# Four chained graph layers on one core: the rows x2 and y kept as two tables, and the row statistics of layer 3 placed ahead of its additions

## The chip, the cores and the metric

The kernel runs on one core of a Trainium2 chip. The metric is the device time of one execution in microseconds (us).

## The reference, cut to what matters

There are N = 100,000 nodes with rows of F = 128 floats, and E = 25,000 edges (src, dst). Four layers each compute `h = relu(layernorm(x))` and add a graph function of h to x. What the change touches is the end of this chain:

```
x2 = x + layer0 + layer1                      # rows of two layers, already summed
h  = relu(layernorm(x2))
z  = (1 + eps) * h + segment_sum(h[dst], src) # layer 2
a  = relu(batchnorm(z @ w1 + b1))             # y below is z @ w1
x3 = x2 + relu(batchnorm(a @ w2 + b2))
h  = relu(layernorm(x3))
out = x3 + segment_sum(edge_weight[:, None] * (h @ W)[dst], src)   # layer 3
```

Both batch norms need the mean and variance of every column over all 100,000 rows. So x2 and y of every node must be stored before x3 of any node can be made, and layer 3 needs x3 of the row at the other end of every edge.

## The kernel before, in words

All five engines run programs written out by hand with semaphores. An edge step handles J = 2 tiles of 127 edges (NS = 99 steps); a dense step handles 256 rows in the first dense passes (ND = 391 steps) and 512 rows in the last two (ND4 = 196 steps). `steps_at(k, r, lag, n)` says that an engine in its iteration k works on step k - lag; all parts of an engine's program follow each other in the order in which they are emitted, and an engine waits in that order. `by_group` hands each partition a run of consecutive rows.

The two row tables lie interleaved in one array `xy_d`: node n has its x2 row (512 B) and right behind it its y row (512 B). `node_xy` sees both as one row of 1 KB; `x2_rows` and `y_rows` see one half of it.

The stages that the change touches, in the order in which they run:

- **Dense pass 1** (`dense1_*`, L552 to L647), beside the sort of the edges: makes the rows after layer 0 for nodes without special treatment and stores them from `X2Z`, 256 KB for a step, of which half are zeros for the y row (L567).
- **Layer 1's edges** (`l1_*`, L1616 to L1771): scatters corrected x2 rows into the table (L1708). The index is twice the node number.
- **Layer 2's edges** (`l2_*`, L1812 to L1957) beside **dense pass 2** (`dense2_*`, L650 to L739): GpSimd gathers for each edge the x2 row of the other end into `G` and of its own end into `XE` (L1872, L1874); the own x2 row and the own y go into the fourth and third quarter of `edge_d` (L1884, L1888). Dense pass 2 reads x2 rows (L657) and writes y rows (L662). What is left of dense pass 2 then runs alone.
- **Replacing y rows** (`replace_y_rows`, L1967): 198 scatters put the y of nodes with edges into the table.
- **Statistics pass** (the block from L2082): for all y rows a transpose (L2156), `relu(bn(.))` on ScalarE (L2142), the product with w2 (L2164) and column statistics on VectorE (L2122). SyncE loads the y rows into four buffers `yb` (L2091, 256 KB each). Beside it GpSimd gathers x2 and y of the other end of every edge, 1 KB a row, into `GXY` (L2107), and SyncE stores them into the first half of `edge_d` (L2096).
- **Last stage** (the block from L2476). Each iteration has one edge step of layer 3 and two dense steps (`half_step`). `go` emits for every engine: first edge part, dense step, second edge part, dense step. A dense step loads x2 and y of 512 rows together into `XYB` (L2188, 512 KB, eight buffers, issued three dense steps ahead of use), transposes y (L2237), does ScalarE's L2206, the product (L2244), ScalarE's L2213, transposes back into `bank[2]` (L2252), adds x2 on VectorE (L2224) and stores (L2193). There is only one `bank[2]`: the transposes of a dense step wait for the previous dense step's L2224 (`p_x.at(s - 1)`).
- An edge step loads `EDGE` (L2344, 512 KB), transposes (L2414), product (L2421), transposes back (L2441, into `E2`), then VectorE adds x2 (L2322 and L2323), takes the row statistics (L2329, L2334), ScalarE takes a root (L2376), VectorE makes the messages and the selection matrix (L2296 to L2315), TensorE sums them (L2384, L2386, two halves), ScalarE carries a row to the next tile (L2396), VectorE copies (L2285), TensorE multiplies (L2433), VectorE adds (L2288), GpSimd scatters into the output (L2455).

VectorE's order in an iteration k of the last stage, before: first part `l3_dve_rows` with messages of step k-7, additions of step k-5, statistics of step k-6; dense step; second part `l3_dve_sums` with the copy of step k-8 and the addition of step k-9; dense step. TensorE's: first half of the sums of k-8, transposes of `EDGE` for k-3, product for k-4; dense step; second half of the sums of k-8, product of k-9, transposes L2441 of k-5; dense step.

Of the kernel before, what the change touches and what calls it, by code (L numbers as in the profile page):

```python
# [5 lines left out]
F = 128  # L6
HID = 256
HEADS, HD = 8, 16
J = 2
# [94 lines left out]
def gnn_kernel(nc, N, E, d, out):  # L104
# [34 lines left out]
    xy_d = dram("xy_d", [2 * N, F])  # L139
    node_xy = xy_d.rearrange("(n c) f -> n (c f)", c=2)  # L140
    x2_rows, y_rows = node_xy[:, 0:F], node_xy[:, F:2 * F]
# [18 lines left out]
    with top:  # L160
# [353 lines left out]
        zeroed = sig("zeroed")  # L514
# [16 lines left out]
        X2Z = sb("X2Z", [128, 4, J, 2 * F], fp32, edge_mem)  # L531
# [12 lines left out]
        x2_groups = by_group(x2_rows, J)  # L544
        xy_groups = by_group(node_xy, J)
        y_groups = by_group(y_rows, J)
# [5 lines left out]
        def dense1_sp(sp):  # L552
            def emit(k, r):
# [6 lines left out]
                for s, b in steps_at(k, r, 4, ND):  # L560
                    P = rows_in(s)
                    sp.wait_ge(d_x1.sem, d_x1.at(s))
                    sp.sem_inc(sp_fence, 1)
                    if isinstance(s, int) and s == 0:
                        sp.wait_ge(zeroed.sem, 1)
                        sp.sem_inc(sp_fence, 1)
                    sp.dma_start(group(xy_groups, s, NF), X2Z[0:P, b, :, :]).then_inc(x_out.sem(b), 16)  # L567
            return emit

        def dense1_dve(dve):  # L570
            if not dense_at[0]:
                dve.memset(X2Z[:, :, :, F:2 * F], 0.0).then_inc(zeroed.sem, 1)

            def emit(k, r):
# [13 lines left out]
                for s, b in steps_at(k, r, 3, ND):  # L588
# [3 lines left out]
                    dve.tensor_tensor(X2Z[0:P, b, :, 0:F], dX[0:P, b, :, :],  # L592
# [3 lines left out]
                    dve.tensor_tensor(X2Z[0:P, b, :, 0:F], X2Z[0:P, b, :, 0:F],  # L596
# [1019 lines left out]
        def l1_dve(dve):  # L1616
            def emit(k, r):
                for s, b in steps_at(k, r, 7, NS):
                    sums_ready(dve, s)
                    dve.wait_ge(fetched2.sem(b), fetched2.at(s, b))  # L1620
                    if begun(s - 4):
# [12 lines left out]
                    dve.tensor_scalar(idx2[:, b, :], by_d.key_s[:, bass.ds(J * s, J)], 2, None, ALU.mult) \  # L1634
                        .then_inc(idx_ready2.sem, 1)
# [57 lines left out]
        def l1_pool(pool):  # L1693
            def emit(k, r):
# [7 lines left out]
                for s, b in steps_at(k, r, 8, NS):  # L1702
# [4 lines left out]
                    for j in range(J):  # L1707
                        pool.indirect_dma_start(  # L1708
                            xy_d, bass.IndirectOffsetOnAxis(ap=idx2[:, b, j:j + 1], axis=0), OUT[:, b, j, :], None,
                            bounds_check=2 * N - 1, oob_is_err=False).then_inc(scattered.sem(b), 16)  # L1710
# [94 lines left out]
        idx_ready.open(2), stored.open(1), stored2.open(1), fetched.open(1), gathered.open(2 * J), ln_made.open(4), rooted.open(1), ln2_made.open(5), rooted2.open(1), h2_made.open(1), turned.open(1)  # L1805
# [6 lines left out]
        def l2_dve(dve):  # L1812
            def emit(k, r):
# [13 lines left out]
                for s, b in steps_at(k, r, 0, NS):  # L1827
                    if begun(s - UNROLL):
                        dve.wait_ge(gathered.sem(b), gathered.at(s - UNROLL, b))
                    dve.sem_inc(dve_fence, 1)  # L1830
                    dve.tensor_scalar(idx[:, b, :], by_s.other[:, bass.ds(J * s, J)], 2, None, ALU.mult) \
                        .then_inc(idx_ready.sem, 1)
                    dve.tensor_scalar(idx2[:, b, :], by_s.key_g[:, bass.ds(J * s, J)], 2, None, ALU.mult) \
                        .then_inc(idx_ready.sem, 1)
# [23 lines left out]
        def l2_pool(pool):  # L1858
            def emit(k, r):
                for s, b in steps_at(k, r, 1, NS):  # L1860
# [11 lines left out]
                    gather(pool, xy_d, s, b, G)  # L1872
                    for j in range(J):
                        pool.indirect_dma_start(XE[:, b, j, 0:F], None, xy_d,  # L1874
# [92 lines left out]
        def replace_y_rows(rows_v, buf):  # L1967

            idx_ready.open(1), fetched.open(1), scattered.open(J)
            with nc.Block() as block:  # L1970
# [12 lines left out]
                def _(dve):  # L1983
                    def emit(k, r):
                        for s, b in steps_at(k, r, 0, NS):
                            if begun(s - 4):
# [3 lines left out]
                            dve.tensor_scalar(idx[:, b, :], by_s.key_s[:, bass.ds(J * s, J)], 2, 1, ALU.mult, ALU.add) \  # L1990
                                .then_inc(idx_ready.sem, 1)
# [3 lines left out]
                def _(pool):  # L1995
                    def emit(k, r):
                        for s, b in steps_at(k, r, 0, NS):
# [4 lines left out]
                            for j in range(J):  # L2002
                                pool.indirect_dma_start(  # L2003
                                    xy_d, bass.IndirectOffsetOnAxis(ap=idx[:, b, j:j + 1], axis=0),
                                    buf[:, b, j, :], None, bounds_check=2 * N - 1, oob_is_err=False) \
# [51 lines left out]
        y4, xy4 = by_group(y_rows, J4), by_group(node_xy, J4)  # L2057
# [463 lines left out]
```

## Time and profile before

| | |
|---|---|
| median of 3 runs | 7529.42 us (7528.66 to 7542.52) |
| the profiled execution, its own time | 7537.8 us |
| its span | 7536.1 us |
| busy share of the span | TensorE 65%, VectorE 69%, ScalarE 47%, GpSimd 39% |
| moved by DMA | 956.79 MB, 127 GB/s over the span |

The table's shares are averages over stages that have different limits; the rows further down go by stage. The profiled execution took 1.7 us more than its span, and 8.4 us more than the median of the runs.

### The profile page before, as it was taken

What the parts mean: (1) busy time and instruction counts of PE and PEld (TensorE: products, weight loads), DVE (VectorE), ACT (ScalarE), POOL (GpSimd) and SP (SyncE); (2) the same over time, 40 slices, a digit from 0 to 9 for tenths busy, and PEclk for the clock granted to TensorE, in tenths of its full rate; (3) what the DMA queues carried; (4) which work ended last, traced back from release to release, by engine and by line L of the source; (5) the groups of instructions that cost most, each with busy time, mean ns of one, the idle gap of its engine ahead of it and who ended that gap; (6) DMA issues with size and microseconds to landing.
All of it is one profiled execution on the core that took longest, in us unless ns stands there. A gap on an engine that the chain in (4) does not pass through costs nothing. (4 is left out here: it accounts for less than half of the span.)

```text
span 7536.1 us, 152550 instructions
## 1 busy us (share of the span) xinstructions
PE 4926.0 (65%) x22056; PEld 3259.4 (43%) x22056; DVE 5201.3 (69%) x21692; ACT 3559.2 (47%) x8853; POOL 2909.6 (39%) x2985
## 2 busy tenths in 40 slices
PE   6777677762338886776555545555888812988887
PEld 3555344541116665555333324344444401445554
DVE  7888788874546666887888857777888822445555
ACT  2555244542323334554555545555555501455554
POOL 1222167226766662222555544443000066522222
PEclk9999999995559999999555556666555556999999
DMA  1333143334446664444344454444333335998886
GB/s 59 109 109 109 53 94 99 110 99 95 99 94 109 112 112 105 111 110 106 93 96 98 98 82 108 108 109 106 94 93 94 93 93 160 332 301 277 276 275 199
DMA packets 1183866, 956.79 MB, mean 127 GB/s; under 512 B 186423, under 2 KB 1023249, under 8 KB 1183636
## 3 DMA queue, kind: packets, MB, share of 16 engines
q1 hardware_dynamic: 1085556, 816.38, 38.2%
q0 software_dynamic: 98080, 138.27, 8.6%
q14 instruction: 199, 1.63, 0.1%
q8 instruction: 31, 0.51, 0.0%
HBM read 584.14 MB, written 375.80 MB: 127 GB/s over the span
## 5 line engine op out<-in xcount | busy, mean ns | idle before, releaser
L509 ACT ACTIVATE dense_mem<-dense_mem,dnm,drs 128x128 f32<-128x128 f32 x1564 | 686.6, 486 | 532.3 <-DVE dnm L494 532.3
L823 PE MATMUL bank<-M,S 128*128 128x128 f32 (+2 forms) x1584 | 538.9, 437 | 557.6 <-DVE OUT L1176 321.1
L1097 POOL DMA_INDIRECT sorted_d<-row,place_i x392 | 376.8, 961 | 901.3 <-DVE place_i L1065 836.3
L737 PE MATMUL bank<-dense_mem,w 128*128 128x256 f32 (+1 forms) x782 | 469.0, 702 | 378.8 <-DVE dense_mem L677 363.7
L823 PEld LDWEIGHTS bank<-M,S 128*128 128x128 f32 x1584 | 359.7, 274 | 780.1 <-issue 455.4
L504 ACT ACTIVATE drs<-dmv,ln_eps 128x2 f32<-128x2 f32 (+1 forms) x782 | 230.1, 294 | 807.0 <-DVE dmv L482 800.0
L799 POOL DMA_INDIRECT G<-in_x_dram,idx x396 | 373.5, 943 | 574.3 <-DVE XE L1460 455.2
L799 POOL DMA_INDIRECT G<-a_d,idx x396 | 401.8, 1015 | 403.4 <-issue 327.1
L2003 POOL DMA_INDIRECT xy_d<-OUT,idx x198 | 194.7, 983 | 907.5 <-DMA OUT<-edge_d 855.0
L835 ACT ACTIVATE M<-bank 1x128 f32<-1x128 f32 (+2 forms) x788 | 209.2, 265 | 706.4 <-PE bank L823 451.3
L1087 PE MATMUL bank<-hot,ident 128*128 128x512 f16 x776 | 236.0, 386 | 374.0 <-DVE place L1057 374.0
L477 DVE BATCH_NORM_STATS2 dst<-dense_mem 128x6 f32<-128x128 f32 x1564 | 376.3, 282 | 143.1 <-issue 124.7
L2455 POOL DMA_INDIRECT out_dram<-X,key_s_by_src x198 | 196.9, 995 | 677.4 <-DVE X L2288 311.8
L645 PE MATMUL bank<-dense_mem,w1r 128*128 128x256 f32 x1564 | 422.5, 393 | 14.0 <-DVE dense_mem L585 9.7
L636 PE MATMUL bank<-w2lr,dense_mem 128*128 128x128 f32 x3128 | 423.2, 279 | 0.9 <-ACT dense_mem L615 0.8
L737 PEld LDWEIGHTS bank<-dense_mem,w 128*128 128x128 f32 x782 | 192.0, 305 | 525.0 <-DVE dense_mem L677 525.0
L636 PEld LDWEIGHTS bank<-w2lr,dense_mem 128*128 128x128 f32 x3128 | 382.5, 193 | 6.2 <-ACT dense_mem L615 1.5
L1296 ACT ACTIVATE hid<-bank,b 128x256 f32<-128x256 f32 x396 | 166.2, 471 | 398.1 <-PE bank L1257 398.1
L615 ACT ACTIVATE dense_mem<-bank,b 128x256 f32<-128x256 f32 (+1 forms) x782 | 325.4, 466 | 53.1 <-PE bank L645 43.3
L799 POOL DMA_INDIRECT G<-xy_d,idx x198 | 186.7, 943 | 421.5 <-issue 378.4
L721 PE MATMUL bank<-ident,dense_mem 128*128 128x128 f32 (+1 forms) x782 | 250.6, 421 | 140.2 <-ACT dense_mem L509 138.5
L2156 PE MATMUL bank<-ident,dense_mem 128*128 128x128 f32 (+1 forms) x784 | 125.4, 284 | 314.9 <-DMA dense_mem<-xy_d 302.3
(277 smaller groups left out, 14545.8 us busy)
## 6 DMA issues: line engine op xcount, KB each, us to landing
xy_d<-X2Z SPq DMA_DIRECT2D x390, 256.0 KB, 2.2
XYB<-xy_d SPq DMA_DIRECT2D x195, 512.0 KB
KQ<-keys_dst SPq DMA_DIRECT2D x396, 128.0 KB
EDGE<-edge_d SPq DMA_DIRECT2D x99, 512.0 KB
dense_mem<-in_x_dram SPq DMA_DIRECT2D x390, 128.0 KB
dense_mem<-xy_d SPq DMA_DIRECT2D x390, 128.0 KB
xy_d<-dense_mem SPq DMA_DIRECT2D x390, 128.0 KB
dense_mem<-xy_d SPq DMA_DIRECT2D x195, 256.0 KB
```

Source lines behind the costliest of these rows:

```text
L477: last = dve.bn_stats(st[0:P, j, :], X[0:P, j, :])
L504: act.activation(rs[0:P, :], mv[0:P, :, 1], ACT.Sqrt, bias=ln_eps[0:P, :]).then_inc(rooted.sem, 1)
L509: last = act.activation(dest[0:P, j, :], X[0:P, j, :], ACT.Relu, bias=nm[0:P, j:j + 1], scale=rs[0:P, j:j + 1])
L615: act.activation(dhid[:, b % 2, m, 0:J * P], bank[1][:, m * W:m * W + J * P], ACT.Relu, bias=b1[:, m:m + 1]).then_inc(d_hid_sb.sem, 1)
L636: last = pe.matmul(bank[2][0:P, j * F:(j + 1) * F], dhid[:, b % 2, m, j * P:(j + 1) * P], w2lr[:, m, F:2 * F], start=(m == 0), stop=(m == 1))
L645: pe.matmul(bank[1][:, m * W:m * W + J * P], w1r[:, m * 128:(m + 1) * 128], dhT[:, b % 2, 0:J * P], start=True, stop=True).then_inc(d_hid. ...
L721: last = pe.transpose(bank[0][:, j * P:(j + 1) * P], dh[0:P, b % 2, j, :], ident[0:P, 0:P])
L737: pe.matmul(bank[1][:, 0:J * P], w1[:, :], dhT[:, b % 2, 0:J * P], start=True, stop=True) \
L799: pool.indirect_dma_start(buf[:, b, j, :], None, table, bass.IndirectOffsetOnAxis(ap=idx[:, b, j:j + 1], axis=0)) \
L823: pe.matmul(SS4[:, j, 0:width], S[:, b % 2, j, :], M[:, b % 2, j, 0:width], start=True, stop=True) \
L1087: last = pe.matmul(bank[4 + b % 2][:, :], ident16[:, :], hot[:, u, :], start=False, stop=True, skip_group_check=True)
L1097: pool.indirect_dma_start(out_rows, bass.IndirectOffsetOnAxis(ap=place_i[:, b, :], axis=0), row[:, b, :], None) \
```

## The change

The interleaved table becomes two, `x2_d` and `y_d`, each with rows of 512 B. What follows from this: dense pass 1 stores x2 alone from `dOut` (128 KB for a step instead of 256 KB, no zeros); gathers and scatters use the node number itself as index (a copy instead of a multiplication on VectorE); dense pass 2 reads and writes 1 KB runs for each partition instead of pairs of 512 B. Layer 2 also stores the x2 rows of `G` into the first quarter of `edge_d`; the statistics pass then gathers and stores y rows only. The last stage loads y and x2 with two DMAs of 256 KB, into `YB` (free once transposed) and `X2B` (free once added), and VectorE waits for the second one itself.

Apart from that, VectorE's additions of layer 3 (step k-5) move from the first part, ahead of the statistics, to the end of the second part; the statistics of step k-6 now follow the messages directly.

```diff
@@ -136,9 +136,8 @@
     edge_d = dram("edge_d", [C, 4 * F])
-    xy_d = dram("xy_d", [2 * N, F])
-    node_xy = xy_d.rearrange("(n c) f -> n (c f)", c=2)
-    x2_rows, y_rows = node_xy[:, 0:F], node_xy[:, F:2 * F]
+    x2_d = dram("x2_d", [N, F])
+    y_d = dram("y_d", [N, F])
     keys_dst = dram("keys_dst", [T, 128])
...
@@ -561,16 +557,10 @@
                     sp.sem_inc(sp_fence, 1)
-                    if isinstance(s, int) and s == 0:
-                        sp.wait_ge(zeroed.sem, 1)
-                        sp.sem_inc(sp_fence, 1)
-                    sp.dma_start(group(xy_groups, s, NF), X2Z[0:P, b, :, :]).then_inc(x_out.sem(b), 16)
+                    sp.dma_start(group(x2_groups, s, NF), dOut[0:P, b, :, :]).then_inc(x_out.sem(b), 16)
             return emit
...
         def dense1_dve(dve):
-            if not dense_at[0]:
-                dve.memset(X2Z[:, :, :, F:2 * F], 0.0).then_inc(zeroed.sem, 1)
-
             def emit(k, r):
...
@@ -589,11 +579,11 @@
                         dve.wait_ge(x_out.sem(b), x_out.at(s - 4, b))
-                    dve.tensor_tensor(X2Z[0:P, b, :, 0:F], dX[0:P, b, :, :],
+                    dve.tensor_tensor(dOut[0:P, b, :, :], dX[0:P, b, :, :],
                                       b2[0:P, :].unsqueeze(1).to_broadcast([P, J, F]), ALU.add).then_inc(d_x1.sem, 1)
...
                     dve.wait_ge(d_prod.sem, d_prod.at(s))
-                    dve.tensor_tensor(X2Z[0:P, b, :, 0:F], X2Z[0:P, b, :, 0:F],
+                    dve.tensor_tensor(dOut[0:P, b, :, :], dOut[0:P, b, :, :],
                                       bank[2][0:P, 0:W].rearrange("p (j f) -> p j f", j=J), ALU.add) \
...
@@ -1828,10 +1817,8 @@
                     dve.sem_inc(dve_fence, 1)
-                    dve.tensor_scalar(idx[:, b, :], by_s.other[:, bass.ds(J * s, J)], 2, None, ALU.mult) \
-                        .then_inc(idx_ready.sem, 1)
-                    dve.tensor_scalar(idx2[:, b, :], by_s.key_g[:, bass.ds(J * s, J)], 2, None, ALU.mult) \
-                        .then_inc(idx_ready.sem, 1)
+                    dve.tensor_copy(idx[:, b, :], by_s.other[:, bass.ds(J * s, J)]).then_inc(idx_ready.sem, 1)
+                    dve.tensor_copy(idx2[:, b, :], by_s.key_g[:, bass.ds(J * s, J)]).then_inc(idx_ready.sem, 1)
                 for s, b in steps_at(k, r, 3, NS):
...
@@ -1882,6 +1869,7 @@
                     sp.dma_start(own_v[s][:, :, 0:F], XE[:, b, :, 0:F]).then_inc(stored.sem(b), 16)
+                    sp.dma_start(edge_v[s][:, :, 0:F], G[:, b]).then_inc(stored.sem(b), 16)
                 for s, b in steps_at(k, r, 8, NS):
...
@@ -2093,7 +2079,7 @@
                             sp.sem_inc(sp_fence, 1)
-                            sp.dma_start(edge_v[s][:, :, 0:2 * F], GXY[:, s % GD, :, :]).then_inc(stored.sem(s), 16)
+                            sp.dma_start(edge_v[s][:, :, F:2 * F], G[:, s % GD, :, :]).then_inc(stored.sem(s), 16)
                     for s in range(NS - GD, NS):
...
@@ -2105,7 +2091,7 @@
                             pool.indirect_dma_start(
-                                GXY[:, s % GD, j, :], None, node_xy,
+                                G[:, s % GD, j, :], None, y_d,
                                 bass.IndirectOffsetOnAxis(ap=by_s.other[:, J * s + j:J * s + j + 1], axis=0)) \
...
@@ -2173,19 +2159,26 @@
         ND8 = 8
-        xy_in = Slots(y_in.sems + x_in.sems).open(1)
-        xy_in.base = y_in.base + x_in.base
+        y4_in = Slots(y_in.sems + stored2.sems).open(1)
+        y4_in.base = y_in.base + stored2.base
+        x4_in = Slots(x_in.sems + stored.sems).open(1)
+        x4_in.base = x_in.base + stored.base
         written = sig("written").open(1)
-        XYB = sb("XYB", [128, ND8, J4, 2 * F])
+        X2B = sb("X2B", [128, ND8, J4, F])
+        YB = sb("YB", [128, ND8, J4, F])
 
...
                     if begun(s - ND8):
+                        sp.wait_ge(p_t.sem, p_t.at(s - ND8))
+                        sp.sem_inc(sp_fence, 1)
+                    sp.dma_start(YB[0:P, b, :, :], group(y4, s, NF4)).then_inc(y4_in.sem(b), 16)
+                    if begun(s - ND8):
                         sp.wait_ge(p_x.sem, p_x.at(s - ND8))
                         sp.sem_inc(sp_fence, 1)
-                    sp.dma_start(XYB[0:P, b, :, :], group(xy4, s, NF4)).then_inc(xy_in.sem(b), 16)
+                    sp.dma_start(X2B[0:P, b, :, :], group(x4_groups, s, NF4)).then_inc(x4_in.sem(b), 16)
                 for s, b in steps_of(n, r, 6, ND4):
...
@@ -2219,9 +2212,10 @@
                     dve.wait_ge(p_b.sem, p_b.at(s))
+                    dve.wait_ge(x4_in.sem(b), x4_in.at(s, b))
                     if begun(s - 4):
                         dve.wait_ge(x3_out.sem(b), x3_out.at(s - 4, b % 4))
-                    dve.tensor_tensor(x3_rows[0:P, b % 4, :, :], XYB[0:P, b, :, 0:F],
+                    dve.tensor_tensor(x3_rows[0:P, b % 4, :, :], X2B[0:P, b, :, :],
                                       bank[2][0:P, :].rearrange("p (j f) -> p j f", j=J4), ALU.add) \
...
@@ -2230,11 +2224,11 @@
                     P = rows4(s)
-                    pe.wait_ge(xy_in.sem(b), xy_in.at(s, b))
+                    pe.wait_ge(y4_in.sem(b), y4_in.at(s, b))
                     if begun(s - 1):
...
                     for j in range(J4):
-                        last = pe.transpose(bank[0][:, j * P:(j + 1) * P], XYB[0:P, b, j, F:2 * F], ident[0:P, 0:P])
+                        last = pe.transpose(bank[0][:, j * P:(j + 1) * P], YB[0:P, b, j, :], ident[0:P, 0:P])
                     last.then_inc(p_t.sem, 1)
...
@@ -2287,6 +2281,13 @@
                                       ALU.add).then_inc(prod_b_sb.sem, 1)
+                for s, b in steps_at(k, r, 5, NS):
+                    dve.wait_ge(hid_ps.sem, hid_ps.at(s))
+                    if begun(s - 4):
+                        dve.wait_ge(msg_made.sem, msg_made.at(s - 4))
+                    dve.tensor_tensor(EX[:, b], EDGE[:, b, :, 0:F], jview(E2[:, 0:W]), ALU.add).then_inc(prod_sb.sem, 1)
+                    dve.tensor_tensor(X4[:, bass.ds(J * s, J), :], EDGE[:, b, :, 2 * F:3 * F], jview(E2[:, W:2 * W]),
+                                      ALU.add).then_inc(prod_sb.sem, 1)
             return emit
...
@@ -2315,16 +2316,10 @@
                     last.then_inc(same_made.sem, 1)
-                for s, b in steps_at(k, r, 5, NS):
-                    dve.wait_ge(hid_ps.sem, hid_ps.at(s))
-                    if begun(s - 4):
-                        dve.wait_ge(msg_made.sem, msg_made.at(s - 4))
-                    dve.tensor_tensor(EX[:, b], EDGE[:, b, :, 0:F], jview(E2[:, 0:W]), ALU.add).then_inc(prod_sb.sem, 1)
-                    dve.tensor_tensor(X4[:, bass.ds(J * s, J), :], EDGE[:, b, :, 2 * F:3 * F], jview(E2[:, W:2 * W]),
-                                      ALU.add).then_inc(prod_sb.sem, 1)
                 for s, b in steps_at(k, r, 6, NS):
...
                         dve.wait_ge(msg_made.sem, msg_made.at(s - 2))
+                    dve.wait_ge(prod_sb.sem, prod_sb.at(s, 1))
                     for j in range(J):
```

Left out here: the same index copy in `l1_dve` and `replace_y_rows`, the table's name in three gathers and scatters, the views by group, `stored.open(2)` in layer 2, and the declarations that go.

## Rows read from the trace of the kernel before

**Rows 1.** Stages: us; busy PE, PEld, DVE, ACT, POOL; PEclk, DMA share, GB/s.
```profile
4400.00:5260.00 860.00, 478.88 (x1630) 340.74 (x1630) 619.76 (x2955) 504.99 (x1517) 373.86 (x396) 0.63 0.44 109
5260.00:6060.00 800.00, 664.02 (x1708) 345.70 (x1706) 649.29 (x2839) 409.51 (x1136) 0.00 (x0) 0.50 0.32 93
6060.00:6329.00 269.00, 0.00 (x0) 0.00 (x0) 23.73 (x99) 0.00 (x0) 194.69 (x198) 0.50 0.29 91
6345.00:6660.00 315.00, 276.28 (x1168) 145.03 (x1168) 143.56 (x207) 152.21 (x197) 179.55 (x190) 0.98 1.04 319
6700.00:7450.00 750.00, 645.41 (x3707) 411.37 (x3708) 418.88 (x1506) 446.50 (x797) 172.20 (x173) 1.00 0.87 277
```

**Rows 2.** Waits in 6700:7450: us in total, times, longest.
```profile
PE bank L2252 <- DVE ystat_mem L2224: 101.2, 89, 1.2
```

**Rows 3.** One iteration of the last stage: start us, us, engine, line.
```profile
7346.16 0.38 PE L2384 MATMUL bank<-M,S 128*1 128x128 f32 x2 [0.20 <-issue]
...
7347.94 0.60 DVE L2315 TENSOR_SCALAR S<-KQ,key_p_by_src,nrm 128x128 f32<-128x128 f32 x2
...
7348.53 1.02 PE L2244 MATMUL bank<-a,w 128*128 128x512 f32 x2
...
7349.39 0.60 PE L2252 MATMUL bank<-ident,pair 128*128 128x128 f32 x4
...
7351.00 0.60 PE L2441 MATMUL bank<-ident,hid 128*128 128x128 f32 x4
7351.01 0.25 ACT L2396 ACTIVATE M<-bank 1x128 f32<-1x128 f32 x1
...
7351.73 0.42 DVE L2322 TENSOR_TENSOR OUT<-EDGE,bank 128x256 f32<-128x256 f32 x1 [3.19 <-PE bank L2441]
...
7351.88 1.02 PE L2244 MATMUL bank<-a,w 128*128 128x512 f32 x2
...
7352.40 0.48 DVE L2329 BATCH_NORM_STATS2 est<-OUT 128x6 f32<-128x128 f32 x2
...
7353.29 0.69 DVE L2224 TENSOR_TENSOR ystat_mem<-XYB,bank 128x512 f32<-128x512 f32 x1
...
7354.12 0.63 PE L2252 MATMUL bank<-ident,pair 128*128 128x128 f32 x4 [1.22 <-DVE ystat_mem L2224]
...
7354.68 0.38 PE L2384 MATMUL bank<-M,S 128*1 128x128 f32 x2
```

**Rows 4.** DMA in 6700:7450: all packets; one load's issues, KB each.
```profile
DMA packets 93427, 207.75 MB, mean 277 GB/s; under 512 B 11271, under 2 KB 22574, under 8 KB 93411
...
XYB<-xy_d SPq DMA_DIRECT2D x177, 512.0 KB
```

**Rows 5.** Busy time in 6682:6686, at the start of the last stage (columns as in rows 1).
```profile
6682.00:6686.00 4.00, 3.80 (x23) 2.51 (x22) 0.69 (x1) 2.88 (x4) 0.00 (x0) 1.00 0.99 385
```

**Rows 6.** The chain early in the last stage: start us, us, what.
```profile
6662.06 3.46 DMA XYB<-xy_d
...
6688.18 6.69 DMA EDGE<-edge_d
```

**Rows 7.** The statistics pass in order of time: three products that follow each other.
```profile
6401.28 1.02 PE L2164 MATMUL bank<-a,w 128*128 128x512 f32 x2
...
6403.01 1.02 PE L2164 MATMUL bank<-a,w 128*128 128x512 f32 x2
...
6404.31 1.02 PE L2164 MATMUL bank<-a,w 128*128 128x512 f32 x2
```

**Rows 8.** Groups by line, 6345:6660: busy us, mean ns, idle before.
```profile
L2107 POOL DMA_INDIRECT GXY<-xy_d,other_by_src x190 | 179.5, 945 | 133.6 <-DMA edge_d<-GXY 91.5 <-issue 42.1
```

**Rows 9.** One line, L2188: ns min/median/max, first and last start.
```profile
L2188 SPq DMA_DIRECT2D XYB<-xy_d x196: 328/333/2398, 6662.1 to 7458.3; - x196
```

**Rows 10.** Two lines: index multiplied (L1831), index copied (L1640); columns as above.
```profile
L1831 DVE TENSOR_SCALAR idx<-other_by_src x99: 157/161/402, 4403.8 to 5211.8; 128x2 int32 x84, 128x2 int32<-128x2 int32 x15
...
L1640 DVE COPY idx<-ss_i x99: 159/160/170, 3564.6 to 4317.9; 128x2 int32 x84, 128x2 int32<-128x2 int32 x15
```

More of the change, by code:

```diff
@@ L511, in relu_norm @@
             last.then_inc(done.sem, 1)
-        zeroed = sig("zeroed")
         x_in = slots("x_in")
@@ L530, in gnn_kernel @@
         dense_mem = sb("dense_mem", [128, 4 * J4 * 2 * F], fp32, edge_mem)
-        X2Z = sb("X2Z", [128, 4, J, 2 * F], fp32, edge_mem)
         part = dense_mem.shape[1] // 8
@@ L543, in gnn_kernel @@
         dyT = shared(6, 7, b=2)
-        x2_groups = by_group(x2_rows, J)
-        xy_groups = by_group(node_xy, J)
-        y_groups = by_group(y_rows, J)
+        x2_groups = by_group(x2_d, J)
+        y_groups = by_group(y_d, J)
         def rows_in(s):
@@ L1633, in emit @@
                     dve.tensor_tensor(OUT[:, b], OUT[:, b], L[:, b, 2, :, :], ALU.add).then_inc(sum_sb.sem, 1)
-                    dve.tensor_scalar(idx2[:, b, :], by_d.key_s[:, bass.ds(J * s, J)], 2, None, ALU.mult) \
-                        .then_inc(idx_ready2.sem, 1)
+                    dve.tensor_copy(idx2[:, b, :], by_d.key_s[:, bass.ds(J * s, J)]).then_inc(idx_ready2.sem, 1)
                 for s, b in steps_at(k, r, 0, NS):
@@ L1708, in emit @@
                         pool.indirect_dma_start(
-                            xy_d, bass.IndirectOffsetOnAxis(ap=idx2[:, b, j:j + 1], axis=0), OUT[:, b, j, :], None,
-                            bounds_check=2 * N - 1, oob_is_err=False).then_inc(scattered.sem(b), 16)
+                            x2_d, bass.IndirectOffsetOnAxis(ap=idx2[:, b, j:j + 1], axis=0), OUT[:, b, j, :], None,
+                            bounds_check=N - 1, oob_is_err=False).then_inc(scattered.sem(b), 16)
             return emit
@@ L1804, in gnn_kernel @@
         LAG = 8
-        idx_ready.open(2), stored.open(1), stored2.open(1), fetched.open(1), gathered.open(2 * J), ln_made.open(4), rooted.open(1), ln2_made.open(5), rooted2.open(1), h2_made.open(1), turned.open(1)
+        idx_ready.open(2), stored.open(2), stored2.open(1), fetched.open(1), gathered.open(2 * J), ln_made.open(4), rooted.open(1), ln2_made.open(5), rooted2.open(1), h2_made.open(1), turned.open(1)
         turned_sb.open(1), prod_ps.open(1), prod_sb.open(1), hid_sb.open(1), turned_b.open(1), turned_b_sb.open(1)
@@ L1871, in emit @@
                         pool.sem_inc(pool_fence, 1)
-                    gather(pool, xy_d, s, b, G)
+                    gather(pool, x2_d, s, b, G)
                     for j in range(J):
-                        pool.indirect_dma_start(XE[:, b, j, 0:F], None, xy_d,
+                        pool.indirect_dma_start(XE[:, b, j, 0:F], None, x2_d,
                                                 bass.IndirectOffsetOnAxis(ap=idx2[:, b, j:j + 1], axis=0)) \
@@ L1989, in emit @@
                             dve.sem_inc(dve_fence, 1)
-                            dve.tensor_scalar(idx[:, b, :], by_s.key_s[:, bass.ds(J * s, J)], 2, 1, ALU.mult, ALU.add) \
-                                .then_inc(idx_ready.sem, 1)
+                            dve.tensor_copy(idx[:, b, :], by_s.key_s[:, bass.ds(J * s, J)]).then_inc(idx_ready.sem, 1)
                     drive(dve, NS, [(emit, 0, (0, NS), (UNROLL, NS))])
@@ L2003, in emit @@
                                 pool.indirect_dma_start(
-                                    xy_d, bass.IndirectOffsetOnAxis(ap=idx[:, b, j:j + 1], axis=0),
-                                    buf[:, b, j, :], None, bounds_check=2 * N - 1, oob_is_err=False) \
+                                    y_d, bass.IndirectOffsetOnAxis(ap=idx[:, b, j:j + 1], axis=0),
+                                    buf[:, b, j, :], None, bounds_check=N - 1, oob_is_err=False) \
                                     .then_inc(scattered.sem(b), 16)
@@ L2056, in gnn_kernel @@
         p_x = sig("p_x").open(1)
-        y4, xy4 = by_group(y_rows, J4), by_group(node_xy, J4)
+        y4, x4_groups = by_group(y_d, J4), by_group(x2_d, J4)
         out4 = by_group(out, J4)
@@ L2080, in gnn_kernel @@
         with ExitStack() as ph:
-            GXY = sb("GXY", [128, GD, J, 2 * F], fp32, ph)
             with nc.Block() as block:
```

## The prediction, made before the changed kernel was run

> **What bounds the kernel now.** I read the busy time by stage first [rows 1], since the shares over the whole span mix stages with different limits. Three stages that the change touches are not limited by bytes. Beside layer 2's edges (4400 to 5260) the DMA share is 0.44 and VectorE is busy 620 of 860 us; dense pass 2 alone (5260 to 6060) has a DMA share of 0.32 and TensorE busy 664, VectorE 649 of 800 us; the replacing of y rows has GpSimd busy 195 of 269 us with 198 scatters. Two stages are different. In the statistics pass (6345 to 6660) the DMA share is 1.04 at 319 GB/s: the queues are full. In the last stage the share is 0.87 at 277 GB/s, TensorE is busy 645 of 750 us at full granted clock, and no engine is at its limit: there something waits.
>
> The waits of the last stage name it [rows 2]: TensorE's L2252 waits for VectorE's L2224 89 times in 750 us, 101.2 us in all. Once per iteration, so an iteration takes 750 / 89 = 8.43 us.
>
> One iteration in order of time shows why [rows 3]; times from its start, 7346.16. TensorE starts the first dense step's product L2244 at 2.37 and its transposes L2252 at 3.23, 0.86 us later. In the second dense step L2244 starts at 5.72, but L2252 only at 7.96, 2.24 us later: 1.38 us are lost. It waits until VectorE's L2224 of the first dense step, 7.13 to 7.82, has emptied the bank. That instruction is late because of VectorE's order: its selection matrix (L2315) is done at 2.38, then it stands 3.19 us until L2441 (from 4.84) has delivered, adds (5.57 to 6.24), takes statistics (to 7.13), and only then comes L2224, whose own input was ready at 3.83. Without the loss this iteration would take 8.52 - 1.38 = 7.14 us.
>
> In the statistics pass three products in a row start 1.73 and 1.30 us apart [rows 7]: 3.03 us for two steps. The short distance is what TensorE does by itself; the long one has the full queues behind it.
>
> **The change part by part.** *Additions behind the statistics.* Now VectorE goes on at 2.38 with statistics of rows added an iteration earlier: 0.89 us (7352.40 to 7353.29 [rows 3]), to 3.27. The first L2224 starts when L2252 has ended, about 3.9, and is done by 4.6. The second L2252, due at 6.58, no longer waits; had the messages ended a microsecond later, it still wouldn't. What comes next on VectorE: the copy needs ScalarE's carried row (done at 5.10), the addition follows, some 0.4 us each as in L2322, to 5.9; the moved additions need L2441 (done 5.44) and take 0.67, to 6.6; the second L2224 needs the transposes that end at 7.18. VectorE is then done near 7.9, and starts the next iteration 0.8 late against TensorE, as it can: its next due time there is the second L2252.
>
> The moved additions free `E2` and the load buffer later. TensorE's next L2441 comes at 7.14 + 4.84 = 12.0, 5.4 us after them. The load of `EDGE` is issued behind them, near 7, and used at the second next iteration's L2414, near 2 x 7.14 + 0.6 = 14.9: 7.9 us to land. The longest landing that the chain shows is 6.69 us [rows 6]. So no wait takes the place of this one, by 1.2 us.
>
> The price: 8.43 to 7.14 at best. I take 7.25, since loads will sometimes come late. The window has 89 iterations, the stage with its ends at the same pace about 92: (8.43 - 7.25) x 92 = **109 us**. At 7.14 it is 119. The drain behind the last dense step is counted at nothing; VectorE's new order may help there too, by less than 1.38 us in each of some 8 iterations, 11 us.
>
> Can the queues carry this? An iteration moves 207.75 MB / 89 = 2.33 MB [rows 4]; at 7.25 us that is 322 GB/s, against 277 now. At the start of the same stage 385 GB/s were moved for 4 us, at a share of 0.99 [rows 5]. At that rate an iteration's bytes take 6.1 us. So yes, with little to spare, and `EDGE` will land later than now.
>
> *Two loads for one in the last stage.* The bytes are the same, in twice as many pieces. SyncE issues one more DMA for each dense step, 0.333 us [rows 9], 0.67 us in an iteration of 7.25; behind it in SyncE's queue stand the store of the output, `EDGE` and the keys, all issued early. VectorE's new wait for `X2B` has all its later work behind it, but the load is issued three dense steps ahead, 1.5 iterations or 10.9 us, and 512 KB landed in 3.46 us with others in flight [rows 6]. Price 0; if that cover is gone, it is the rival below.
>
> The row for a first load is 3.46 us for 512 KB [rows 6], and what shows of a second one is SyncE's 0.333 us [rows 9]. The Trainium skill, "DMA: Bandwidth & Descriptors", speaks against such a split: under "Rules for kernel authors" it says to coalesce transfers into large ones, and under "Anatomy of one DMA" it gives about 2.0 us fixed plus bytes / 436e3. By that, an estimate, 512 KB take 3.2 us, near the row, and two of 256 KB take 5.2 us one after the other: 196 x 2.0 = 392 us lost if each stood on the path, instead of nothing if loads overlap.
>
> *One kilobyte less for each gathered row.* In the statistics pass the gathers move 512 B a row instead of 1 KB, and so do the stores; 99 x 2 x 128 KB = 26 MB of about 100 MB (319 GB/s x 315 us [rows 1]) go. At the same rate the rest needs 315 x 0.74 = 234 us, below TensorE's 195 x 1.30 = 254 [rows 7]; the y rows also come in longer runs. So TensorE becomes the limit. GpSimd has two gathers for two dense steps: 945 ns and 42.1 / 190 = 0.22 us of issue each [rows 8], 2.33 a pair; the replacing pass's 269 / 198 = 1.36 us a scatter [rows 1], 2.72 a pair, is the far bound. TensorE's pair takes 2.60. Hence 2.65 for two steps instead of 3.03: 98 x 0.38 = **37 us**. Bounds: 42 us at 2.60, 0 at 3.03.
>
> *The store added in layer 2.* 99 stores of 128 KB, SyncE's issue 0.33 us each by the nearest row [rows 9]. Behind it stand the own y rows' store and the keys for a later step; GpSimd's gather waits for both stores of four steps ago, over 30 us back (860 / 99 = 8.7 us a step). Price 0; at worst 99 x 0.33 = 33 us.
>
> *The rest.* An index copied takes 160 ns, multiplied 161 [rows 10]: 0. Scatters keep their 512 B rows: 0. Dense pass 2's longer runs, and the zeros that dense pass 1 no longer stores (391 x 128 KB = 51 MB), relieve queues that stand at a third: 0. They could hide a gain; I leave 20 us for it at the low end.
>
> **The sum.** 109 + 37 = 146 us. The profiled execution's own time is 7537.8 (span 7536.1 and 1.7 around it): 7537.8 - 146 = 7392. The median of the runs lies 8.4 lower, by which it is 7383; I say 7385.
>
> **The rivals.** *The queues set the pace of the last stage.* For it: the share is 0.87 already, a smaller piece costs at least as much for its bytes, and `EDGE` has only 1.2 us to spare. Against: 385 GB/s [rows 5]. At 300 GB/s an iteration takes 2.33 / 0.300 = 7.8 us, the stage gains 0.63 x 92 = 58, the whole 95: about 7440. Chance 0.15.
>
> *The statistics pass keeps its pace*, because gathers and their stores go round four buffers and SyncE waits for them in order. For it: GpSimd's idle time before L2107 is mostly for the store, 91.5 us [rows 8]. Against: the same round trip gets half the bytes. Then 109 alone: about 7422. Chance 0.08.
>
> *Nothing changes in the last stage*: 277 GB/s is all that its mixture can do over long, and the wait only moves to the loads. The rate in [rows 5] speaks against it. With 37 or less: 7495 to 7530. Chance 0.04, half of it within 0.2%.
>
> *Slower: the second load is not hidden.* If each dense step waited for its own second load, at half the landing of 512 KB, 1.73 us [rows 6], the price is 196 x 1.73 = 339 us, and the time 7385 + 339, about 7720. It decides from 146 / 196 = 0.74 us for a dense step on. For it: SyncE's one queue and an almost full set of engines. Against: three dense steps of lead. Chance 0.03.
>
> **How the numbers follow.** The forecast has 0.70: 7385, of itself 7350 to 7420. Low end 7345: 119 + 42 and the 20 us, off the median, and a little of the drain. High end 7450: the queues' rival, and within it part of the statistics pass. About 0.17 is left outside. Faster by over 0.2% (15 us, about what a measurement of this kernel can tell from no change): 0.70 + 0.15 + 0.08 + half of 0.04 = 0.95; within: 0.02; slower: 0.03.
>
> **What would show it.** In the profile after: L2252's wait for L2224 nearly gone, L2244 to L2252 0.86 us in both dense steps, an iteration of 7.1 to 7.4 us, 315 to 330 GB/s there; products of the statistics pass 1.30 apart in most steps, its DMA share under 0.95. The prediction is wrong if TensorE's L2414 or L2237 waits for its load in most iterations, or VectorE for `X2B`, or if GpSimd's gathers hold the statistics pass.

## The result, and the profile after

The changed kernel took 7344.81 us (median of four runs, 7341.12 to 7348.08) against 7529.04 us for the kernel before beside it: a ratio of 0.9751, 95% interval 0.9734 to 0.9768. It is 184 us faster. Faster was forecast with 0.95, and it came; the figure of 7385 us was 40 us too high, and the measured median lies 0.2 us under the low end of the range, so the forecast missed its range. The profiled execution took 7346.3 us, its span 7344.6; between the two profiled spans lie 191.5 us.

The busy time by stage of the changed kernel, with the columns of [rows 1]:

```profile
4400.00:5250.00 850.00, 475.83 (x1622) 339.88 (x1622) 613.07 (x2934) 499.39 (x1510) 371.79 (x394) 0.62 0.48 125
5250.00:6050.00 800.00, 663.98 (x1706) 345.80 (x1706) 650.35 (x2846) 409.71 (x1138) 0.00 (x0) 0.50 0.30 93
6060.00:6323.00 263.00, 0.00 (x0) 0.00 (x0) 20.30 (x95) 0.00 (x0) 194.13 (x198) 0.50 0.29 91
6340.00:6620.00 280.00, 263.30 (x1178) 151.01 (x1179) 144.14 (x210) 153.57 (x199) 179.21 (x190) 0.96 0.90 276
6680.00:7290.00 610.00, 610.00 (x3608) 406.81 (x3607) 409.98 (x1458) 442.97 (x773) 168.28 (x172) 1.00 0.97 330
```

The first three stages take about as long as before. In the statistics pass (fourth line) the DMA share fell from 1.04 to 0.90. In the last stage TensorE is busy 610 of 610 us, where it was 645 of 750: it is the limit now, and a DMA share of 0.97 doesn't stop it.

The two ends of each stage show where the time went. One line each: nanoseconds of one (shortest, median, longest), first and last start. In the kernel before, the statistics pass (L2122), the last stage's dense steps (L2224), and its edge steps (L2285, the whole stage, then the part at a steady pace):

```profile
L2122 DVE BATCH_NORM_STATS2 ystat_mem<-bank x196: 331/699/701, 6349.4 to 6652.6; 128x512 f32 x184, 128x6 f32<-128x512 f32 x11, 128x6 f32<-128x160 f32 x1
...
L2224 DVE TENSOR_TENSOR ystat_mem<-XYB,bank x196: 645/687/690, 6673.0 to 7487.3; 128x512 f32<-128x512 f32 x195, 40x512 f32<-40x512 f32 x1
...
L2285 DVE COPY hT<-bank x99: 409/417/425, 6708.5 to 7519.9; 128x256 f32<-128x256 f32 x99
...
L2285 DVE COPY hT<-bank x87: 415/417/420, 6708.5 to 7438.8; 128x256 f32<-128x256 f32 x87
```

The same lines in the changed kernel (L2108, L2218, L2279):

```profile
L2108 DVE BATCH_NORM_STATS2 ystat_mem<-bank x196: 332/699/701, 6343.6 to 6602.6; 128x512 f32 x184, 128x6 f32<-128x512 f32 x11, 128x6 f32<-128x160 f32 x1
...
L2218 DVE TENSOR_TENSOR ystat_mem<-X2B,bank x196: 673/688/690, 6623.3 to 7305.8; 128x512 f32<-128x512 f32 x195, 40x512 f32<-40x512 f32 x1
...
L2279 DVE COPY hT<-bank x99: 409/425/426, 6655.5 to 7328.5; 128x256 f32<-128x256 f32 x99
...
L2279 DVE COPY hT<-bank x85: 424/425/426, 6676.4 to 7273.2; 128x256 f32<-128x256 f32 x85
```

The statistics pass took 303.2 us and takes 259.0: 44.2 less. The dense steps of the last stage took 814.3 and take 682.5: 131.8 less. Behind them (span minus last start) 48.8 became 38.8: 10.0 less. All that is ahead of the statistics pass is 5.8 shorter, and the change between the two stages 0.3 longer: 191.5 in all. An edge iteration at a steady pace took (7438.8 - 6708.5) / 86 = 8.49 us and takes (7273.2 - 6676.4) / 84 = 7.10 us.

One iteration of the last stage after the change, to be laid beside [rows 3]:

```profile
7005.19 0.38 PE L2379 MATMUL bank<-M,S 128*1 128x128 f32 x2
7005.30 0.69 DVE L2218 TENSOR_TENSOR ystat_mem<-X2B,bank 128x512 f32<-128x512 f32 x1 [0.67 <-PE bank L2246]
...
7007.56 1.02 PE L2238 MATMUL bank<-a,w 128*128 128x512 f32 x2
7007.57 0.48 DVE L2324 BATCH_NORM_STATS2 est<-OUT 128x6 f32<-128x128 f32 x2
...
7008.42 0.60 PE L2246 MATMUL bank<-ident,pair 128*128 128x128 f32 x4
...
7009.27 0.69 DVE L2218 TENSOR_TENSOR ystat_mem<-X2B,bank 128x512 f32<-128x512 f32 x1 [0.82 <-PE bank L2246]
...
7010.90 1.02 PE L2238 MATMUL bank<-a,w 128*128 128x512 f32 x2
7010.99 0.41 DVE L2288 TENSOR_TENSOR OUT<-EDGE,bank 128x256 f32<-128x256 f32 x1
...
7011.77 0.60 PE L2246 MATMUL bank<-ident,pair 128*128 128x128 f32 x4
...
7011.97 0.38 SPq L2339 DMA_DIRECT2D EDGE<-edge_d  x1
...
7012.30 0.38 PE L2379 MATMUL bank<-M,S 128*1 128x128 f32 x2
```

The transposes L2246 follow the product L2238 by 0.86 us in the first dense step (7007.56 to 7008.42) and by 0.87 in the second (7010.90 to 7011.77, where it was 2.24). L2218 now stands ahead of the additions (L2288) and waits for TensorE, no longer the other way round. The waits in 6750:7250 (us in total, times, longest) say so:

```profile
DVE ystat_mem L2218 <- PE bank L2246: 99.2, 141, 0.9
...
PEld bank L2246 <- issue: 74.5, 282, 0.3
```

The first line is the old wait turned round, on an engine that has time for it; the second is the weight loads' own gaps, beside running matmuls. No wait of TensorE's for VectorE or for a load is left in this stretch (in 6620:7345, the whole last stage, TensorE's L2409 waits 1.3 us for `EDGE`, in 3 places).

### The profile page after: what moved, and what is told of

It reads as the page before. It is cut to its first block and busy times, and to the rows that moved or that the text cites. A ratio compares the mean times of both kernels' runs of the same rounds, so it can differ in the third digit from the quotient of the medians.

```text
span 7344.6 us, 153740 instructions
## 1 busy us (share of the span) xinstructions
PE 4880.9 (66%) x22056; PEld 3264.8 (44%) x22056; DVE 5204.5 (71%) x21691; ACT 3566.1 (49%) x8853; POOL 2909.9 (40%) x2985
## 5 line engine op out<-in xcount | busy, mean ns | idle before, releaser
L1990 POOL DMA_INDIRECT y_d<-OUT,idx x198 | 194.7, 983 | 907.1 <-DMA OUT<-edge_d 858.6
L727 PEld LDWEIGHTS bank<-dense_mem,w 128*128 128x128 f32 x782 | 191.9, 304 | 527.3 <-DVE dense_mem L667 527.3
L789 POOL DMA_INDIRECT G<-x_d,idx x198 | 186.7, 943 | 423.4 <-issue 380.6
L711 PE MATMUL bank<-ident,dense_mem 128*128 128x128 f32 (+1 forms) x782 | 251.2, 422 | 139.6 <-ACT dense_mem L508 138.3
L488 DVE RECIPROCAL ers<-ers 128x2 f32<-128x2 f32 x693 | 114.9, 166 | 308.6 <-ACT ers L503 295.8
```

The lines of the kernel that those rows point to most:

```text
L711: last = pe.transpose(bank[0][:, j * P:(j + 1) * P], dh[0:P, b % 2, j, :], ident[0:P, 0:P])
L727: pe.matmul(bank[1][:, 0:J * P], w1[:, :], dhT[:, b % 2, 0:J * P], start=True, stop=True) \
L789: pool.indirect_dma_start(buf[:, b, j, :], None, table, bass.IndirectOffsetOnAxis(ap=idx[:, b, j:j + 1], axis=0)) \
```

## The experiments

Eleven runs in three sets (the first four below, the next three with the shorter loop, the last three). The kernel before took 7530.8, 7541.2 and 7527.1 us beside them, so ratios are compared, and stages within the profiles. The cuts of code below are shortened: fences, some waits and index expressions are left out. The expectations count the pass over the y rows and the last stage from load to load (333 and 874 us before); the text counts the pass from the first to the last start of its statistics (303.2 before).

**Which half of the change gave what.** The order of VectorE's work alone, in the kernel before:

```
 def l3_dve_sums:  ... X4 += E4
+    for s, b in steps_at(k, r, 5, NS): EX = EDGE + E2;  X4 = EDGE + E2
 def l3_dve_rows:  ...
-    for s, b in steps_at(k, r, 5, NS): EX = EDGE + E2;  X4 = EDGE + E2
     for s, b in steps_at(k, r, 6, NS):
+        dve.wait_ge(prod_sb.sem, prod_sb.at(s, 1))
```

> The kernel before with one edit: in layer 3 VectorE makes the two additions behind the sums (ahead of the second dense step) and the row statistics at the head of its part, as the changed kernel does; one table of x2 and y rows, one load of 512 KB per dense step and the gather of both rows in the statistics pass stay. Theory (VectorE's order alone freed the last stage): the pass over the y rows stays at 333 us, the iteration of the last stage falls from 8.43 to 7.1 to 7.25 us, and the last stage is 120 to 141 us shorter, 7390 to 7410 us in all. Rival (the second table is needed for it, since y rows are released early and move in packets of their own): the iteration stays above 7.7 us, and the time is over 7450 us.

The complement is the changed kernel with this edit undone:

> The changed kernel with the additions and the row statistics of layer 3 put back into their old order; two tables, two loads per dense step, x2 rows stored in layer 2. Theory: the pass over the y rows takes 289 us as in the changed kernel, the last stage keeps its iteration of 8.4 us and its 874 us, and the time is 7475 to 7490 us. Together with the order alone the savings add up to the change's 185 us within 10 us. Rival (the two tables also feed the last stage): its iteration falls below 8.2 us, and the savings of the two parts add up to more than the whole.

The order alone: 7385.17 us, ratio 0.9806 (0.979 to 0.9822). Both stages in its profile:

```profile
L2122 DVE BATCH_NORM_STATS2 ystat_mem<-bank x196: 332/699/700, 6343.3 to 6643.7; 128x512 f32 x184, 128x6 f32<-128x512 f32 x11, 128x6 f32<-128x160 f32 x1
...
L2224 DVE TENSOR_TENSOR ystat_mem<-XYB,bank x196: 646/687/690, 6664.1 to 7347.7; 128x512 f32<-128x512 f32 x195, 40x512 f32<-40x512 f32 x1
```

The pass over the y rows stays at 300.4 us; the dense steps take 683.6, as after the whole change, with one table and one load of 512 KB. The theory holds and its rival falls: the gain of the last stage needs no second table.

The tables alone: 7484.46 us, ratio 0.9937 (0.9921 to 0.9954). The waits of its last stage, 6750:7350:

```profile
DVE OUT L2316 <- PE bank L2435: 204.0, 69, 3.3
...
PE bank L2246 <- DVE ystat_mem L2218: 88.0, 70, 1.3
```

The old stall is there in full, 1.26 us in each of 70 iterations; the iteration is (7378.9 - 6706.9) / 78 = 8.6 us, a little over the 8.4 expected. The savings are 145.6 and 46.3 us, 191.9 together against 184.2 for the whole (189.1 in its second measurement, below). They add up within the 10 us expected and the 12 us that the interval of each ratio leaves. In the old order the tables are not free in the last stage: its dense steps take 822.0 us (6613.8 to 7435.8), 7.7 more than before, in one execution each; why is not shown, and in the new order nothing of it is left.

**What in the new order counts.** Two other orders, both with the additions behind the first L2218:

```
 def l3_dve_sums:
+    for s, b in steps_at(k, r, 5, NS): EX = EDGE + E2;  X4 = EDGE + E2     # adds_first
     hT = E3;  X4 += E4
-    for s, b in steps_at(k, r, 5, NS): EX = EDGE + E2;  X4 = EDGE + E2
```

> The changed kernel with the two additions of layer 3 at the start of VectorE's second part (ahead of the copy and the addition of the sums) in place of its end. Theory (it is enough that the first dense step's sum comes ahead of them): the iteration stays at 7.1 us and the time within 15 us of the changed kernel's. Rival (they must stand last, so that TensorE's transposes of the edge step are done when VectorE comes to them): VectorE waits for TensorE there, the iteration grows by 0.3 us or more, and the time by 30 us or more.

In the other one the additions stay at the end, and the loop over bn_stats and bn_aggr moves from the end of l3_dve_rows to the place behind them.

> The changed kernel with the row statistics of layer 3 also put at the end of VectorE's second part, right behind the additions of the same iteration, and none left ahead of the first dense step. Theory (what stalled was the dense step's sum behind additions that wait for TensorE): most of the gain stays, with the iteration at 7.1 to 7.6 us and the time at 7345 to 7395 us; what is lost is ScalarE's square root, which now waits in front of the dense activations. Rival (the early statistics are what fills VectorE's wait): the iteration goes back to 8 us or more, 7430 us or more.

They took 7339.05 us (0.9745, 0.9728 to 0.9761) and 7335.5 us (0.9738, 0.9722 to 0.9754), neither to be told from the change's 0.9751. In the first, VectorE does wait for TensorE there, 52.0 us in 500, and nothing comes of it: the dense steps take 6614.6 to 7296.6, 682.0 us. In the second, 6750:7250:

```profile
ACT ers L2371 <- DVE emv L2301: 140.0, 59, 2.4
DVE ystat_mem L2218 <- PE bank L2246: 99.2, 71, 1.5
```

ScalarE's square root waits 2.4 us in an iteration, as expected, in front of dense activations (in the kernel before it waited 181.7 us in 89, 2.0 each). The iteration is 7.10 us all the same, so the loss that the theory allowed for didn't come. Taking the statistics ahead of the additions is not what pays; each of the three orders pays in which the first L2218 doesn't stand behind additions that wait for L2436.

**How near the queues were.** An added store in each dense step of the last stage:

```
+    for s, b in steps_of(n, r, 4, ND4):
+        sp.wait_ge(x4_in.sem(b), x4_in.at(s, b))
...
+        sp.dma_start(group(xtra4, s, NF4)[:, 0:2, :], X2B[0:P, b, 0:2, :]).then_inc(xtra.sem(b), 16)   # 0:4 for 256 KB
```

> The changed kernel with one more transfer in each dense step of the last stage: SyncE also stores 128 KB of the x2 rows that it loaded to a table that nothing reads. Theory (the DMA queues don't set the pace at 7.11 us an iteration): two more transfers of 128 KB an iteration are hidden for the most part, and the last stage grows by less than 25 us. Rival (the queues are at their limit at some 325 GB/s): 0.25 MB an iteration cost 0.8 us each, and the last stage grows by 75 us or more.

> As the run with 128 KB, with 256 KB for each dense step. Theory (the queues hold up to the 385 GB/s that stretches of the kernel before showed): 2.86 MB an iteration take 7.4 us, and the last stage grows by 20 to 50 us. Rival (limit at 325 GB/s): 0.5 MB an iteration cost 1.6 us each, 150 us or more.

One execution each, 7385.52 and 7396.16 us. Their dense steps run from 6639.2 to 7347.3 (708.1 us, 25.6 more than the changed kernel's) and from 6635.3 to 7355.6 (720.3, 37.8 more). In 6750:7250 the changed kernel, then 128 KB, then 256 KB:

```profile
6750.00:7250.00 500.00, 500.00 (x2955) 333.36 (x2955) 336.64 (x1201) 362.71 (x633) 138.67 (x142) 1.00 0.97 330
```
```profile
6750.00:7250.00 500.00, 486.70 (x2846) 321.73 (x2844) 322.94 (x1149) 349.02 (x610) 132.45 (x135) 1.00 1.01 353
```
```profile
6750.00:7250.00 500.00, 490.13 (x2814) 319.53 (x2814) 320.05 (x1140) 345.29 (x603) 131.48 (x134) 1.00 1.04 384
```

The queues moved 384 GB/s over 500 us, so 330 GB/s was not their limit: the rival's 75 and 150 us are far off. TensorE is idle for 13.3 us of the 500 with 128 KB and for 9.9 with 256 KB, and all of it stands ahead of L2419, the transposes of `EDGE`. The waits name their load. The changed kernel has none in this stretch. First 128 KB, then 256 KB:

```profile
PE bank L2419 <- DMA EDGE<-edge_d: 12.9, 20, 1.4
```
```profile
PE bank L2419 <- DMA EDGE<-edge_d: 5.5, 28, 0.7
```

So the added stores make `EDGE` late, the load to which the prediction gave only 1.2 us to spare. With 128 KB the last stage grew by 25.6 us where under 25 was forecast; with 256 KB, twice the bytes, by 37.8, with an iteration of 7.47 us (6701.8 to 7299.7, 80 steps). Why the smaller store costs more for its bytes is not shown, nor whether bytes or packets delay `EDGE`. The changed kernel stands close under this limit: an iteration moves some 2.34 MB (330 GB/s x 7.10 us), and 0.26 MB more, 11%, already cost time.

**What paces the statistics pass now.** The changed kernel without the gathers:

```
-    sp.wait_ge(gathered.sem(s), gathered.at(s, s))
-    pool.indirect_dma_start(G[:, s % GD, j, :], None, y_d, ...)
```

> The changed kernel without GpSimd's gathers of y rows in the pass over the y rows; SyncE's stores to the edge rows stay, of what the buffer holds, so layer 3 works on other y rows. Theory (the pass is paced by TensorE, VectorE and ScalarE now): it stays within 10 us of 289 us. Rival (gathers still hold it): it falls by 25 us or more.

One execution, 7349.99 us; the pass takes 253.1 us (6355.8 to 6608.9) against 259.0. In 6360:6610 of the changed kernel, and without gathers:

```profile
PEld bank L2142 <- ACT a L2128: 65.6, 130, 1.3
...
PEld bank L2142 <- DMA dense_mem<-y_d: 9.9, 20, 1.3
```
```profile
PEld bank L2128 <- ACT a L2114: 61.3, 138, 0.8
...
PEld bank L2128 <- DMA dense_mem<-y_d: 1.0, 2, 0.5
```

The gathers still hold up a load of y rows here and there, 6 us in all. The rest is TensorE's, at 253.1 / 195 = 1.30 us a step: without gathers it is busy 248.6 of these 250 us, and the weight loads' wait for ScalarE stands beside running matmuls. In the kernel before, in 6365:6640, the loads of x2 and y rows held TensorE itself:

```profile
PE bank L2156 <- DMA dense_mem<-xy_d: 26.0, 66, 3.4
```

With two tables that is 1.8 us, in 6 places. Whether the halved gathers or the longer runs of the y rows' loads did this, no run separates.

**A stand that the change didn't touch.** In layer 2 VectorE's trace shows an empty stretch once in four steps, in the kernel before (L477, in 4450:5150) as after:

```profile
DVE dst L477 <- issue: 79.7, 19, 4.8
```

The edit takes two copies out of its loop:

```
 def l2_dve:                                      def l2_pool:
-    dve.wait_ge(gathered ...); fence            +    pool.wait_ge(gathered ...); fence
-    dve.tensor_copy(idx[:, b, :], ...)          +    pool.tensor_copy(idx[:, b, :], ...)
-    dve.tensor_copy(idx2[:, b, :], ...)         +    pool.tensor_copy(idx2[:, b, :], ...)
```

> The changed kernel with layer 2's two copies of gather indices made by GpSimd ahead of its gathers in place of VectorE; the same work otherwise. In layer 2 VectorE stands 4 us once in four iterations, at the turn of its loop, for nothing that the trace shows, and in the stages with shorter loop bodies it doesn't. Theory (the length of the loop's body is what costs it): with two copies and their waits fewer in each iteration, the stand falls below 1 us, and the time by 50 to 85 us. Rival (the stand doesn't hang on the length at this size): only the copies' 0.3 us an iteration go, and GpSimd's gathers come no earlier: within 30 us of the changed kernel.

> The kernel with GpSimd's copies of layer 2's indices, and in VectorE's loop of layer 2 two copies of the same size in the place of the old ones, into tiles that nothing reads, waiting for nothing and waited for by nobody. Theory (the length of the loop's body brings the 4 us stand): the stand is back at 4 us in four iterations, and the time within 15 us of the changed kernel's. Rival (what helped is that VectorE no longer waits for gathers there and GpSimd makes its own indices): the time stays within 15 us of 0.962 of the kernel before.

> The changed kernel once more, beside the two that follow on the same chip: 0.975 of the kernel before.

> Additions and row statistics of layer 3 both at the end of VectorE's second part, with GpSimd's copies of layer 2's indices. The two edits touch different stages, so their savings should add: -93 us for layer 2 and 0 to -9 us for layer 3 against the changed kernel, 0.961 to 0.962 of the kernel before. Rival: what the shorter layer 2 gained is lost again in the last stage, above 0.965.

The shorter loop took 7252.06 us, 0.9619 (0.9603 to 0.9635): by the ratios some 100 us less than the change, (0.9751 - 0.9619) x 7541, or 94 by the changed kernel's second ratio of 0.9744; more than the 85 expected. With the padding it took 7344.45 us, 0.9755 (0.9739 to 0.9771), beside 7338.07 us, 0.9744 (0.9728 to 0.976), for the changed kernel. VectorE's wait at the turn in 4450:5150 of the changed kernel, the shorter loop and the padded one:

```profile
DVE dst L476 <- issue: 85.3, 19, 5.4
```
```profile
DVE dst L476 <- issue: 8.3, 20, 0.5
```
```profile
DVE dst L478 <- issue: 89.4, 19, 5.6
```

The DMA queue of instruction loads in the same stretch of the same three (packets, MB, share):

```profile
q14 instruction: 101, 0.83, 0.4%
```
```profile
q14 instruction: 12, 0.10, 0.0%
```
```profile
q14 instruction: 101, 0.83, 0.5%
```

Two idle copies and a fence a step bring 4.7 us a turn (89.4 / 19) and the instruction packets back, so it is not the waits that went with the copies: it is the length, or where the loop's code lies. The two were not separated, since the shorter loop also has a shorter stretch ahead of its first turn (866 VectorE records up to the end of that turn in place of 922). The version with both edits took 7242.69 us, 0.9617 (0.9601 to 0.9633): the fastest median, not told apart from the shorter loop alone. Its gain on the changed kernel beside it is 95.4 us, in the range of the sum of both.

## Why the mechanism held and the size did not

**The mechanism stood, step by step.** L2252's wait for L2224 was to vanish, and did. By the walk through [rows 3] the second L2246 was due at 6.58 and the additions were to end near 6.6; they came at 6.58 (7011.77 - 7005.19) and 6.6 or so (L2288 from 5.80, and L2289 behind it until 6.54). `EDGE` was to be issued near 7; it was at 6.78, and no wait for it shows. VectorE starts its next iteration 0.8 late against TensorE (L2218 of the second dense step ends at 7005.99), as it can. The 109 us were put on the order alone, and the run with the order alone gave its 130.7 us in the dense steps.

**The term of 109 us for the last stage** is the step that failed: with its ends it measured 141.8. The mechanism was right; the size was off in four places. The iteration was to go to 7.25 us; it went to 7.10, since no load came late at the steady pace: 0.15 x 92 = 14 us. The pace before was 8.49 us, not 8.43: 750 us were divided by the 89 waits of [rows 2], which is not the number of iterations in it (6 us). The drain was counted at nothing with a bound of 11; it gave 10.0, and VectorE's order made it (38.6 us from L2224's last start to the end with the order alone, 48.2 with the tables alone, 48.8 before). And the dense steps ahead of the first edge step, which had no term, gave 3.3: 35.5 us from L2224's first start to L2285's, now 32.2. The sum is 109 + 14 + 6 + 10 + 3 = 142. The bound of 7.14 was itself no bound: it was read from one iteration of 8.52. From the mean pace the same loss gives 8.49 - 1.38 = 7.11, which is what came.

**The term of 37 us for the statistics pass** measured 44.2. The pace after was right, 2.65 us for two steps (259.0 / 195 x 2 = 2.66). The pace before was not: [rows 7] give 3.03 for one pair, and the pass as a whole 303.2 / 195 x 2 = 3.11. At 98 pairs, 0.08 is 7 us. That TensorE becomes the limit was right, to 6 us.

**The terms of zero.** SyncE's second issue costs 349 ns at the median (L2181) and nothing of the time: in the new order the dense steps take 683.6 us with one load and 682.5 with two. The prediction's estimate of 392 us came from the formula in the Trainium skill, "DMA: Bandwidth & Descriptors", "Anatomy of one DMA", which the page gives for DMAs issued from GpSimd, while SyncE issues these loads. Nothing of the 392 us shows here, since the loads overlap. The store in layer 2 shows as a rate, 109 to 125 GB/s in that stage, and the stage keeps its length. The 5.8 us ahead of the statistics pass come from what was counted at zero with 20 us left for it; on one chip that pass began at 6343.3 with the order alone and at 6334.9 with the tables, 8.4 us earlier (6335.0 and 6337.6 in the two other kernels of that set, which have the tables too). So it is the tables, and the place is dense pass 1: its last sum starts 8.6 us earlier. First the order alone, then the tables alone:

```profile
L596 DVE TENSOR_TENSOR X2Z<-X2Z,bank x391: 418/420/422, 119.9 to 1711.4; 128x256 f32<-128x256 f32 x195, 80x256 f32<-80x256 f32 x1
```
```profile
L586 DVE TENSOR_TENSOR dense_mem<-dense_mem,bank x391: 417/420/422, 121.0 to 1702.8; 128x256 f32<-128x256 f32 x195, 80x256 f32<-80x256 f32 x1
```

Most likely it is the zeros that this pass no longer stores; that part was not run by itself.

**The range.** Its low end took 119 + 42 and the 20 us and only a little of the drain. What came was 128 + 3 + 10 for the stage, 44 and 6. The drain (10 of 11) and the rest (6 of 20) stayed inside their bounds; the pace of the last stage (128 against 119) and the statistics pass (44 against 42) went beyond theirs. Both paces of before had been read too short, one from a count of waits and one from three products, and what was counted at zero all fell on the same side. That the miss is only 0.2 us is luck: 14 us of the 20 went unused and made up for most of what the other terms had too little, and the medians lie 184.2 us apart where the two profiled executions lie 191.5.

**The rivals.** Queues as the pace of the last stage fell: 330 GB/s beside a busy TensorE, and 384 when pushed. A statistics pass held by its gathers fell: it gained 44.2 us, and without any gathers it is only 6 us shorter. A wait that only moves to the loads of the last stage fell: none is left at the steady pace. The second load is hidden.

## What to carry to other kernels

When an engine's queue holds an instruction that waits for a later result ahead of one that another engine waits for, swap them, and look only at that pair: where else the moved work stood, and whether the statistics went first, made no difference that these three orders could show. Price a stage from its first and last start over its whole count, before and after; a count of waits and three products from a timeline were off by 0.7 and 2.6% here, and that made 13 us of the miss; an allowance for late loads that didn't come and a drain put at nothing made 24 more. After a gain, read the new limit from the profile (TensorE busy 610 of 610 us) and push the nearest other one, to know how much of the next gain it will allow.

## What the runs showed of the hardware that was not expected

A DMA share near 1 didn't mean full queues. The share was 0.97 at 330 GB/s with TensorE never waiting for a load, and 1.04 at 384 GB/s where it waited for `EDGE`; the statistics pass of the kernel before showed 1.04 at 319 GB/s [rows 1], and TensorE waited for its loads there. So neither the share nor the rate alone told whether loads held a stage up; the waits did.

A loop on VectorE had a step in its price. Layer 2's body has 280 traced VectorE records for a turn of four steps, and each turn had a stand of 4.5 us (85.3 / 19) with some five packets of 8 KB on the queue of instruction loads (101 packets and 0.83 MB in 20 turns); at 260 records the stand was 0.4 us (8.3 / 20) and 12 packets were left. The next longest loops of the changed kernel, of 220 and 228 records, turn in 0.3 us (from the branch to VectorE's next record). The Trainium skill ("Runtime: NRT & Kernel Launch", "Instruction fetch mechanics") tells of such a stall where a taken branch leads out of the instructions held on the chip. The packets agree with that; where exactly the step lies between 260 and 280, and whether the length alone or also the place of the code sets it, no run here shows.
